# Folded router keys moved forward, context in one product, attention rows in one rounded product

## The diff under test

The folded keys are multiplied behind `cond(0)`, into another PSUM bank, and copied by ScalarE ahead of the rounding of the convolution weights; Wq is loaded behind the second half of the mask, into the space of the later half of x1, whose load waits for the keys. The context takes one product with both groups' columns in one 128 x 128 operand, and two bias additions on 64 partitions each. The attention rows take one float32r product over 64 rows, the rounded high parts above the low parts; VectorE makes the two parts, and GpSimd rounds the 0/1 matrix that they are multiplied with. All else is as before.

```diff
-        emb_rep = sb("emb_rep", [P, NG, P])
+        emb_rep = sb("emb_rep", [P, P])
+        att_parts = sb("att_parts", [2 * B, NT, KC], F32R)
+        batch_rows_r = sb("batch_rows_r", [2 * B, P], F32R)
-        wq_sb = h32[:, 0, :]
+        wq_sb = x1[:, 1, 0, :]
-        ctx_ps = bank[7][:, 0:NG * C]
-        keys_ps = bank[4][:, 0:Q * E]
+        ctx_ps = bank[7][:, 0:C]
+        keys_ps = bank[1][:, 0:Q * E]
...
             load_mask(1)
+            sp.dma_start(wq_sb, wq).then_inc(wq_in, 16)
...
+            sp.wait_ge(keys_mm, 1)
             load_x1(1)
-            sp.wait_ge(cond_mm, 2 * Q)
-            sp.dma_start(wq_sb, wq).then_inc(wq_in, 16)
...
             nc.gpsimd.memset(ones, 1.0).then_inc(ones_ok, 1)
+            pool.wait_ge(const_in, 16)
+            nc.gpsimd.tensor_copy(batch_rows_r[:, :], cpart("batch_rows", 2 * B)).then_inc(rows_ok, 1)
...
             hi_of_cond(0, 3)
+            act.wait_ge(keys_mm, 1)
+            nc.scalar.copy(folded_keys[:, :, :], keys_ps.rearrange("p (q e) -> p q e", q=Q)).then_inc(keys_ok, 1)
...
             load_table(ACT.Exp, 2)
-            act.wait_ge(keys_mm, 1)
-            nc.scalar.copy(folded_keys[:, :, :], keys_ps.rearrange("p (q e) -> p q e", q=Q)).then_inc(keys_ok, 1)
...
-            for v in range(2):
-                at = 2 * ER + v * ER
-                nc.vector.tensor_copy(emb_rep[:, :, at:at + BG], part("emb_t").rearrange("p (g b) -> p g b", g=NG)).then_inc(emb_ok, 1)
+
+            for g in range(NG):
+                for v in range(2):
+                    at = (NG - 1 - g) * 2 * ER + v * ER
+                    nc.vector.tensor_copy(emb_rep[:, at:at + BG], part("emb_t")[:, g * BG:(g + 1) * BG]).then_inc(emb_ok, 1)
...
             dve.wait_ge(ctx_mm, 1)
-            nc.vector.tensor_tensor(ctx32[:, :, :], ctx_ps.rearrange("p (g o) -> p g o", g=NG),
-                                    part("ctx_bias").unsqueeze(1).broadcast_to([P, NG, C]), ALU.add).then_inc(ctx_step, 1)
+            for g in range(NG):
+                first = (NG - 1 - g) * 2 * ER
+                nc.vector.tensor_tensor(ctx32[2 * ER:P, g, :], ctx_ps[first:first + 2 * ER, :], part("ctx_bias", first + 2 * ER, first),
+                                        ALU.add).then_inc(ctx_step, 1)
...
                                     cpart("batch_tile", B).unsqueeze(2).broadcast_to([B, NT, KC]), ALU.mult).then_inc(soft, 1)
+            dve.wait_ge(soft, 6)
+            nc.vector.tensor_copy(att_parts[0:B], att_tiles[:, :, :]).then_inc(soft, 1)
+            dve.wait_ge(soft, 7)
+            nc.vector.tensor_tensor(att_parts[B:2 * B], att_tiles[:, :, :], att_parts[0:B].bitcast(F32), ALU.subtract).then_inc(soft, 1)
             lo_of_w(2)
...
-                    pe.wait_ge(emb_ok, 2)
-                    for g in range(NG):
-                        mm = pe.matmul(ctx_ps[:, g * C:(g + 1) * C], emb_rep[:, g, :], part("ctx_w_t"), start=True, stop=True)
-                    mm.then_inc(ctx_mm, 1)
+                    pe.wait_ge(emb_ok, 4)
+                    pe.matmul(ctx_ps, emb_rep[:, :], part("ctx_w_t"), start=True, stop=True).then_inc(ctx_mm, 1)
...
-            pe.wait_ge(soft, 6)
-            pe.wait_ge(const_in, 16)
-            pe.matmul(att_rows_ps, cpart("batch_rows", B), att_tiles[:, :, :].rearrange("b t k -> b (t k)"),
+            pe.wait_ge(soft, 8)
+            pe.wait_ge(rows_ok, 1)
+            pe.matmul(att_rows_ps, batch_rows_r[:, :], att_parts[:, :, :].rearrange("b t k -> b (t k)"),
                       start=True, stop=True).then_inc(att_mm, 1)
...
             cond(0)
+            pe.wait_ge(s_masked, 2)
+            pe.wait_ge(wq_in, 16)
+            for q in range(Q):
+                mm = pe.matmul(keys_ps[:, q * E:(q + 1) * E], wq_sb[:, q * P:(q + 1) * P], part("keys_t"), start=True, stop=True)
+            mm.then_inc(keys_mm, 1)
             pe.wait_ge(s_masked, Q)
...
             for n, c in enumerate(CHUNKS):
+                if n == 2:
+                    pe.wait_ge(keys_ok, 1)
...
             h_lo_terms(1)
-            pe.wait_ge(wq_in, 16)
-            for q in range(Q):
-                mm = pe.matmul(keys_ps[:, q * E:(q + 1) * E], wq_sb[:, q * P:(q + 1) * P], part("keys_t"), start=True, stop=True)
-            mm.then_inc(keys_mm, 1)
             pe.wait_ge(gelu_ok, 2 * Q)
```

More of the change, by code:

```diff
@@ L180, in adaln_attn_ffn @@
         w2_hi0_ok = sem("w2_hi0_ok")
-        mlp_mm, mlp_gelu = sem("mlp_mm"), sem("mlp_gelu")
+        mlp_mm, mlp_gelu, rows_ok = sem("mlp_mm"), sem("mlp_gelu"), sem("rows_ok")
         soft, att_exp_ok, att_mm, att_rows_ok = sem("soft"), sem("att_exp_ok"), sem("att_mm"), sem("att_rows_ok")
@@ L425, in _ @@
                            cpart("onehot", P, 2 * ER).unsqueeze(1).broadcast_to([P - 2 * ER, M * GROUPS, BG])).then_inc(onehot_ok, 1)
-            act.wait_ge(ctx_step, 3)
+            act.wait_ge(ctx_step, 4)
             context_weights(slice(2 * ER, 3 * ER), ctx_hi)
@@ L592, in _ @@
             nc.vector.memset(bias_rhs[2 * B:P].bitcast(F32), 0.0).then_inc(zeros_ok, 1)
-            nc.vector.memset(emb_rep[:, :, :], 0.0).then_inc(zeros_ok, 1)
+            nc.vector.memset(emb_rep[:, :], 0.0).then_inc(zeros_ok, 1)
             dve.wait_ge(w2_in[0], 16)
@@ L647, in _ @@
                 lo_of_cond(0, q)
-            dve.wait_ge(ctx_step, 1)
-            nc.vector.tensor_copy(ctx_hi[:, :, :], ctx32[:, :, :]).then_inc(ctx_step, 1)
             dve.wait_ge(ctx_step, 2)
-            nc.vector.tensor_tensor(ctx_lo[:, :, :], ctx32[:, :, :], ctx_hi[:, :, :].bitcast(F32), ALU.subtract).then_inc(ctx_step, 1)
+            nc.vector.tensor_copy(ctx_hi[2 * ER:P], ctx32[2 * ER:P]).then_inc(ctx_step, 1)
+            dve.wait_ge(ctx_step, 3)
+            nc.vector.tensor_tensor(ctx_lo[2 * ER:P], ctx32[2 * ER:P], ctx_hi[2 * ER:P].bitcast(F32), ALU.subtract).then_inc(ctx_step, 1)
             dve.wait_ge(s_lo_ok, Q)
@@ L907, in _ @@
             pe.wait_ge(zeros_ok, 3)
-            pe.wait_ge(ctx_step, 1)
+            pe.wait_ge(ctx_step, 2)
             cond(0)
+            pe.wait_ge(s_masked, 2)
[3 more added lines that the diff above has]
+            mm.then_inc(keys_mm, 1)
             pe.wait_ge(s_masked, Q)
@@ L1049 @@
         "eye": rows_of(np.tile(np.eye(B, dtype=f), (2, 1))),
-        "batch_rows": rows_of((b[:, None] % BT == p[None, :] % BT).astype(f)),
+        "batch_rows": rows_of(np.tile((b[:, None] % BT == p[None, :] % BT).astype(f), (2, 1))),
         "batch_tile": rows_of((b[:, None] // BT == np.arange(NT)[None, :]).astype(f)),
```

## What the kernel has to compute

```python
# conditioning: a small MLP gives each batch row 8 attention weights over kernels
h = gelu(cond @ W0 + b0); h = gelu(h @ W1 + b1)
att = softmax(h @ W2 + b2)
y = einsum('boi,bih->boh', einsum('bk,koi->boi', att, weight), x) + (att @ bias_k)[:, :, None]
# sparse attention block and residual
attn = einsum('ds,td->st', w1, w2) * sparse_mask
x = x + gelu(einsum('bds,st->bdt', y, attn) + b2)
# grouped convolution over positions, with a context added per batch row and channel
ctx = einsum('nd,od->no', cond, c_weight)
z = conv1d(x, weight, padding=4, groups=4) + ctx[:, :, None] + bias[None, :, None]
# feed-forward layer with routed low-rank parts
q = einsum('bi,ki->bk', z.mean(axis=1), Wq)
coeffs = softmax(einsum('bk,ek->be', q, lora_keys) / sqrt(128))
h = einsum('bsi,eir->bser', z, lora_down)
x = x + einsum('bsi,oi->bso', z, W_org) + einsum('be,bser,ero->bso', coeffs, h, lora_up)
```

## The kernel as it stood

| | value |
|---|---|
| median of 3 runs | 130.34 us (130.32 to 131.2) |
| the profiled execution's own time | 131.45 us |
| its span | 129.6 us |
| TensorE busy | 126.1 us (97%) |
| VectorE busy | 91.0 us (70%) |
| ScalarE busy | 52.0 us (40%) |
| granted TensorE clock | 1.0 of full speed |

### Profiler output for the unedited kernel

One profiled execution on the slowest core, in us unless ns is written; L12 is line 12 of the kernel. 1 busy time (PEld: TensorE's weight loads), 2 busy tenths in 40 slices (PEclk: granted clock), 3 DMA queues, 4 the chain that ended last, 5 costly groups with the idle time before them and its releaser, 6 DMA issues.

```text
span 129.6 us, 1649 instructions
## 1 busy us (share of the span) xinstructions
PE 126.1 (97%) x620; PEld 105.4 (81%) x620; DVE 91.0 (70%) x150; ACT 52.0 (40%) x89; POOL 0.4 (0%) x5
## 2 busy tenths in 40 slices
PE   6999999999999999999999999999999999999992
PEld 6877889888898878888788887888887888898891
DVE  4547999988999969999799994699901853002231
ACT  4159507999757573682505750250001430000000
POOL 1000000000000000000000000000000000000000
PEclk9999999999999999999999999999999999999999
DMA  4999999933899892052997000000260000000232
GB/s 133 298 392 348 402 349 404 416 154 79 215 240 277 280 366 85 0 126 63 251 207 162 0 0 0 0 0 0 95 233 0 0 0 0 0 0 5 92 143 89
DMA packets 14423, 19.14 MB, mean 148 GB/s; under 512 B 9136, under 2 KB 9808, under 8 KB 13520
## 3 DMA queue, kind: packets, MB, share of 16 engines
q1 hardware_dynamic: 14320, 18.53, 45.1%
q10 hardware_dynamic: 96, 0.51, 1.4%
HBM read 14.84 MB, written 4.19 MB: 147 GB/s over the span
## 4 chain that ended last, share of the span: by engine, by line
PE 97%; DVE 0%; POOLq 0%; issue 0%
PE bank L736 14%; PE bank L735 14%; PE bank L734 14%; PE bank L730 10%; PE bank L755 8%; PE bank L816 6%; PE bank L817 6%; PE bank L822 6%; PE bank L751 6%; PE bank L727 3%; PE bank L800 2%; PE bank L792 2%; PE bank L797 1%; PE bank L796 1%; PE bank L803 1%; PE bank L744 1%
## 5 line engine op out<-in xcount | busy, mean ns | idle before, releaser
L589 DVE TENSOR_TENSOR x<-bank,x 128x512 f32<-128x512 f32 x7 | 4.6, 686 | 14.9 <-PE bank L736 14.9
L735 PE MATMUL bank<-s_hi,cond_lo_sb 128*128 128x512 f32 (+1 forms) x36 | 13.2, 366 | 0.0
L734 PE MATMUL bank<-s_hi,cond_hi_sb 128*128 128x512 f32 (+1 forms) x36 | 13.2, 366 | 0.0
L735 PE MATMUL bank<-z_hi_sb,ffn_lo 128*128 128x512 f32 (+1 forms) x36 | 13.2, 365 | 0.0
L736 PE MATMUL bank<-z_lo_sb,ffn_hi 128*128 128x512 f32 (+1 forms) x36 | 13.2, 365 | 0.0
L736 PE MATMUL bank<-s_lo,cond_hi_sb 128*128 128x512 f32 (+1 forms) x36 | 13.2, 365 | 0.0
L734 PE MATMUL bank<-z_hi_sb,ffn_hi 128*128 128x512 f32 (+1 forms) x36 | 13.2, 365 | 0.0
L816 PE MATMUL bank<-z_hi_sb,down_hi 128*128 128x512 f32 x32 | 12.8, 400 | 0.0
L817 PE MATMUL bank<-z_hi_sb,down_lo 128*128 128x512 f32 x32 | 12.5, 390 | 0.0
L543 DVE STREAM_TRANSPOSE mask_sb<-bank 128x512 f32<-128x512 f32 x8 | 7.9, 1067 | 3.6 <-PE bank L803 3.6
L375 ACT CAST z_hi_sb<-mask_sb 128x512 fp32r<-128x512 f32 x8 | 5.0, 620 | 11.6 <-DVE mask_sb L543 11.6
(11 more groups left out here) (125 smaller groups left out, 248.9 us busy)
## 6 DMA issues: line engine op xcount, KB each, us to landing
x_sb<-in_x SPq DMA_DIRECT2D x8, 256.0 KB, 7.2
x<-in_x_t SPq DMA_DIRECT2D x2, 1024.0 KB, 7.9
spilled<-x SPq DMA_DIRECT2D x8, 256.0 KB, 3.2
x_sb<-spilled SPq DMA_DIRECT2D x8, 256.0 KB, 4.6
out<-x SPq DMA_DIRECT2D x7, 256.0 KB, 2.5
w_raw<-in_attn_w SPq DMA_DIRECT2D x4, 256.0 KB, 4.9
w_raw<-in_attn_w2t SPq DMA_DIRECT2D x4, 256.0 KB, 5.1
mask_sb<-in_mask SPq DMA_DIRECT2D x2, 512.0 KB, 7.0
```

The costliest lines, as they stand in the source:

```text
L734: pe.matmul(dst, lhs_hi, rhs_hi, start=first, stop=False)
L735: pe.matmul(dst, lhs_lo, rhs_hi, start=False, stop=False)
```

## Measured

Change in run time: +1.0%.

| | before | after |
|---|---|---|
| median | 130.39 us (4 runs, 130.32 to 131.2) | 131.95 us (4 runs, 131.54 to 132.16) |
| ratio to before | | 1.0102, 95% interval 1.0054 to 1.015 |
| profiled execution, its span | 131.45 us, 129.6 us | 131.54 us, 129.4 us |
| the two compared again, medians | 130.81 us (23 runs, 130.29 to 131.5) | 131.76 us (12 runs, 131.12 to 132.46) |
| ratio of that comparison | | 1.0066, 95% interval 1.0041 to 1.0091 |

The change makes the kernel slower. Four runs of each side put the loss at 1%, the larger sample at 0.66%, and the intervals overlap. In the larger sample the means are 130.86 and 131.76 us, a loss of 0.91 us before rounding. Single executions of the kernel before differ by over 1 us, so four of them are a thin base.

A forecast was written before the change was run, and what follows sets the result against it. The prediction took TensorE, busy 97% of the span, to bound the kernel, but its 0.46 us saving to be lost waiting for VectorE's delayed mix. So 130.34 + 0.4 gave about 130.7 us, range 129.9 to 131.2 us.

The forecast's parts named there:

- TensorE reaches the first conditioning products about 0.46 us sooner: TensorE's queue ahead of the first conditioning products: merged context product saves 0.28 us, single-pass attention rows 0.18 us.
- VectorE is 0.45 us later with mix: VectorE, no idle time from 11.4 to 22 us: two dependent operations behind att_tiles, 0.20 us apart, delay mix about 0.45 us.
- TensorE waits for mix and starts 0.40 to 0.45 us later: First conditioning products: TensorE, arriving sooner, waits for VectorE's mix and starts them 0.40 to 0.45 us later than before.
- The keys cancel, their early load costs nothing, the context's extra copies hide in VectorE's idle time: Keys' 0.79 us only moves from near 60 us; their 256 KB load lands before 23 us; context copies precede the softmax, free.
- The delay is all that is added, so 130.34 + 0.4 = 130.7 us: Behind the first conditioning products TensorE's queue is the old one, with slack before each operand, so the 0.4 us delay stays.
- The base of 130.34 us: Time taken for the whole kernel before the change, 130.34 us, to which the forecast added 0.4 us.
- The way to the other side, 129.9 us if mix doesn't start the products or VectorE absorbs the two operations: At the first conditioning products, the strongest opposing case: TensorE's saving of 0.46 us is kept, giving 129.9 us.

## Afterwards

### Why the prediction was wrong

The main cause of the measured loss is the pair of VectorE operations that split the attention rows. They lie on VectorE's chain from the softmax to mix (the operand of the first conditioning products), which has no idle time to take them up, and they make that stage start later. Taking the attention part out brought the ratio to the kernel before from 1.0066 to 1.0007; the part alone, without the new places of keys and context, gave 1.0052. In the comparison of twelve runs with 23, 0.57 us of the loss of 0.91 us is inside the span and 0.33 us outside it. The part inside the span comes from where the two operations stand: put into VectorE's idle time at 93 us, in the kernel without the attention part, they left the span as before (129.14 against 129.21 us). They still raised the time outside the span from 1.80 to 2.13 us there. But they don't do that alone: with the attention rows and without the merged context, which adds three VectorE operations of its own, that time was 1.82 us. Why it rises when both are in stays open.

- **TensorE reaches the first conditioning products about 0.46 us sooner: a little too much.** From one neighbour to the next, the context product took 0.47 us of TensorE's queue before and 0.24 us after (10.32 - 9.85 and 9.42 - 9.18), the attention rows 0.36 and 0.23 us (13.15 - 12.79 and 12.12 - 11.89). That is 0.36 us; the single attention product costs more than half of the two pieces that it replaces. The products just ahead of those on mix start 9.17 us behind the MLP's second gelu instead of 9.55 us.
- **VectorE is 0.45 us later with mix: right in kind, too small.** It is 0.57 us: from att_tiles to the next large operation 0.71 us instead of 0.14 us. The prediction took 0.20 us from one small operation to the next; here the steps from att_tiles over the two new operations to the large one are 0.24, 0.22 and 0.25 us.
- **TensorE waits for mix and starts 0.40 to 0.45 us later: right in kind, the size in part by luck.** In the traces, the products on mix start 10.87 us behind the second gelu instead of 10.48 us, 0.39 us later, with a wait of 0.61 us, in which TensorE's saving is lost. But the prediction read from the weight loads, which began 0.05 us behind the end of mix, that mix released the products before the change. The products themselves started 0.24 us behind it and without a wait, against 0.06 us when they do wait, so TensorE was the later one by 0.18 us. The delay taken 0.12 us too small and this slack left out nearly cancel: 0.57 - 0.18 = 0.39 us.
- **The keys cancel, their early load costs nothing, the context's extra copies hide in VectorE's idle time: right as far as the runs resolve it.** The keys alone gave a ratio of 0.9997, keys and context together 1.0007, and mix starts 9.55 us behind the gelu in both, as before.
- **The delay is all that is added, so 130.34 + 0.4 = 130.7 us: this step failed, in both of its terms.** The sum left out the 0.33 us outside the span, which no row of before shows, since none of its rows begins or ends there. With it the additions come to 0.39 + 0.33 = 0.72 us instead of 0.4 us. The measured 0.91 us has 0.19 us more inside the span than the traces show; the interval of the ratio runs from 0.5 to 1.2 us (0.0041 and 0.0091 of 130.9), so this remainder isn't resolved.
- **The base of 130.34 us, the sum's other term, was low.** It is the median of three executions; over 35 executions the kernel before has 130.87 us, from 130.27 to 131.97. Both 131.95 us (four executions) and 131.76 us (twelve) lie outside the range of 129.9 to 131.2 us. From the forecast 130.7 us to 131.76 us it is 1.06 us: 0.47 us is the base (130.81 us beside those twelve), 0.33 us the time outside the span, and the rest of 0.26 us isn't resolved.
- **The way to the other side, 129.9 us if mix doesn't start the products or VectorE absorbs the two operations: didn't occur, and was priced too high.** After the change mix starts them. Before it TensorE did, by 0.18 us, and that is the most that a shorter TensorE queue can gain here: with the merged context, and the two operations out of the way, the products started 10.30 us behind the gelu, 0.05 us behind the end of mix. The 0.46 us couldn't have been kept.

One thing that differs between executions is TensorE's pace at the start. In the trace of before its 512-column products start 0.43 us apart until about 7.1 us of the span and 0.23 us apart behind it, in the kernel after the switch comes by about 6 us; in both, TensorE had been fed products from 1.0 us on, and the mean granted clock is listed as 1.0. The Trainium skill, "TensorE: Matmul & The Clock Gate", section "Wait — 56ns, not 53.3ns?", gives 426.7 ns from start to start at 512 columns for the lower clock level (1.2 GHz) and 215.7 ns for the higher (2.4 GHz). The trace agrees with the first and shows 0.227 us, somewhat more, for the second. No run showed the switch to depend on the change: with the keys and context in, the mean span was 129.12 us, with the kernel before 129.10 us.

### What to carry to other kernels

An engine that is busy 70% of the span can still be without a gap for 8 us, and there two operations of 0.2 us delayed the handover by 0.57 us, where the product that they made possible saved 0.13 us on the engine that is busy 97%. Before work is moved from one engine to another, find the next handover between the two and ask which of them arrives last there: a saving on the other one is lost in the wait, and a delay costs only what goes beyond its lead (here 0.18 us). Read that lead from the products' starts, as weight loads run ahead of them. Take the base from as many executions as the spread demands, compare traces from a common event to a common event and not by their spans, and set the time less the span beside the span.

### What the runs showed of the hardware that was not expected

The time outside the span depends on the program. It was 1.76 to 1.88 us in every run with a recorded span of the kernels with 150 to 153 busy VectorE instructions, and 2.08 to 2.19 us in every run of the two kernels with 155, the whole change and the one with the two late operations. Adding two short operations in idle time raised it by 0.33 us. It steps; it doesn't grow with each instruction, since 150 and 153 give the same. The total over all engines doesn't set it: with the two operations in GpSimd's queue instead it was 1.82 us at 1652 instructions in the trace, with the whole change 2.14 us at 1650. What sets the step wasn't shown: no kernel with other kinds of VectorE operations, or with 154 or more than 155 of them, was run. The Trainium skill, "Runtime: NRT & Kernel Launch", section "Instruction fetch mechanics", says that each engine's instructions are fetched in blocks of fixed size and that crossing a block's end is mostly hidden. No run here shows whether such an end is behind this step.

GpSimd's first operation on a 32 x 64 tile took 1.24 us with a cast to float32r, and the subtraction behind it 0.37 us, where VectorE took 0.18 and 0.21 us. Its rounding of the 64 x 128 matrix took between 0.28 and 0.57 us in different executions.
